# Two stacked LSTM layers with routed and spline networks: the low part of the state moved from GpSimd to VectorE, the tile gather over 128 rows

## Chip, cores and metric

The kernel runs on one core of a Trainium2 chip. The metric is device time in microseconds of one execution of the whole program, from inputs in HBM to the output in HBM; lower is better. Engines are named as the profile names them: PE is TensorE (PEld its weight loads), DVE is VectorE, ACT is ScalarE, POOL is GpSimd, SP is SyncE, which here only issues DMAs.

## What is computed

Input `x` has 16 sequences of 128 steps with 128 features. Each of two blocks runs an LSTM over its input and adds a per-token network of the LSTM's output to the input. Cut to what matters:

```python
def lstm(x, h0, Wx, Wh, b):                 # both layers, carried over 128 steps
    def step(carry, xw_t):
        prev_h, prev_c = carry
        i, f, o, g = split(xw_t + prev_h @ Wh, 4)
        next_c = sigmoid(f) * prev_c + sigmoid(i) * tanh(g)
        next_h = sigmoid(o) * tanh(next_c)
        return (next_h, next_c), next_h
    ...

def ffn0(xf):                               # of every token
    cluster_idx = argmax(calibrate(xf @ cluster_sigs.T))
    local_idx = argmax(calibrate(xf @ sigs.T) of that cluster)
    tile_idx = cluster_idx * 8 + local_idx  # one of 64 tiles
    comp = tanh(gelu(xf @ compress_w1 + compress_b1) @ compress_w2 + compress_b2)
    hh = relu(comp . spline_w1[tile_idx] + spline_b1[tile_idx])
    mag = hh . spline_w2[tile_idx] + spline_b2[tile_idx]
    return layernorm(xf + mag * directions[tile_idx] * output_scale)

def ffn1(x):                                # 64 units with 16 inner relus each
    s = x @ Win + bin_
    return ((relu(s[..., None] * W1 + b1) * W2).sum(-1) + b2) @ Wout + bout

x = x + ffn0(lstm(x, cond, ...L0))
x = x + ffn1(lstm(x, cond, ...L1))
```

## The kernel before

The 128 time steps are cut into 16 chunks of 8 steps, so a chunk has 8 x 16 = 128 tokens. The program is written out as 20 rounds (`ROUNDS`, line 41); in round r layer 0 runs chunk r, the token network of layer 0 treats chunk r - 1, layer 1 runs chunk r - 2 (two half-steps late), and the last network treats chunks r - 3 and r - 4. Each round has 16 half-steps: even ones are a step of layer 0, odd ones a step of layer 1. Every engine has one instruction stream in program order, written by hand in this pattern; semaphores join them. Nothing reorders the work: what comes when is set by tables such as `ROUTE_AT`, `SPLINE_AT` and `INNER_AT` (lines 49 to 53), which put one piece of the token networks into slot 0, 1, 2 or 3 of a half-step.

One step of an LSTM layer goes around four engines. PE multiplies the previous state with the recurrent weights into PSUM (`h_part`, line 475). The state is held as two fp16 parts, `h_high` and `h_low`, and the weights as three bf16 parts: 12 products with the high part (wait on `part_ready[l][0]`), then 8 with the low part (wait on `part_ready[l][1]`), line 497. ACT takes the tanh of all four gates (`gates`, line 701). DVE forms `mixed` (line 929: three products of the gates with one another) and the new cell state (line 936, also called `gates`, since it is kept in that tile). ACT takes its tanh (`cell_tanh`, line 705). Then two engines form the state from `mixed` and `cell_tanh`: DVE the product rounded to fp16 (`h_high`, line 942), POOL the product in fp32 (`h_now`, line 390) and, after it, the difference of the two, rounded to fp16 (`h_low`, line 393):

```python
nc.vector.tensor_tensor(h_high..., mixed[l][:, 0], cell_tanh[l][:, :], ALU.mult)   # DVE, L942
nc.gpsimd.tensor_tensor(h_now..., mixed[l][:, 0], cell_tanh[l][:, :], ALU.mult)    # POOL, L390
nc.gpsimd.tensor_tensor(h_low..., h_now[l][:, :], h_high..., ALU.subtract)         # POOL, L393
```

DVE's order in a half-step is: `mixed`, slot 0, cell state, slot 1, `h_high`, slots 2 and 3; then the same for the other layer. The slots hold the route steps (`calibrate`, `first_of_largest`, lines 961 to 1020), the spline and norm steps (`spline_step`, line 1034), the sums `inner` (line 1031) and `o_tok` (line 1088); in rounds 0 and 1 also the set-up (`set_up`, line 852).

POOL's order in a round is: the pair `h_now`, `h_low` of every half-step, and between these `one_hot` of the chosen tile at half-step 7 (line 411), `x1_keep` at 8, `x_beta` at 10 and `rstd` at 11 (line 418), each behind its own waits.

The tile's row is fetched as a product: PE turns the one-hot (line 618), ACT copies it as `one_hot_t` (line 746), and PE multiplies it with the table of 64 rows and 193 columns, which is held in three bf16 parts, in three products over 64 rows (`gather`, line 530). The bias of the compression is added to the scores by a product over 3 rows (line 563).

Of the kernel before, what the change touches and what calls it, by code (L numbers as in the profile page):

```python
# [7 lines left out]
ALU = mybir.AluOpType  # L8
ACT = mybir.ActivationFunctionType
# [6 lines left out]
STEPS = 8  # L16
# [107 lines left out]
def build(nc, io, out):  # L124
    with ExitStack() as ctx:
# [17 lines left out]
        biasb = sb("biasb", [3, CH], BF16)  # L143
# [3 lines left out]
        ones3 = sb("ones3", [3, TOK], BF16)  # L147
# [25 lines left out]
        table = sb("table", [NT, C_ALL])  # L173
        table_r = sb("table_r", [NT, C_ALL])
        tableb = sb("tableb", [NT, 3, C_ALL], BF16)
# [40 lines left out]
        one_hot_t = sb("one_hot_t", [NT, TOK], BF16)  # L216
# [100 lines left out]
        def _(sp):  # L317
# [19 lines left out]
            sp.dma_start(table[:, C_W1:C_B1], io["L0_ffn_spline_w1"].rearrange("n i g -> n (i g)")).then_inc(w_table, 16)  # L337
            sp.dma_start(table[:, C_B1:C_W2], io["L0_ffn_spline_b1"]).then_inc(w_table, 16)
            sp.dma_start(table[:, C_W2:C_B2], io["L0_ffn_spline_w2"].rearrange("n g o -> n (g o)")).then_inc(w_table, 16)
            sp.dma_start(table[:, C_B2:C_DIR], io["L0_ffn_spline_b2"]).then_inc(w_table, 16)  # L340
            sp.dma_start(table[:, C_DIR:C_ALL], io["L0_ffn_directions"]).then_inc(w_table, 16)
# [29 lines left out]
        def _(pool):  # L371
# [7 lines left out]
            nc.gpsimd.memset(ones3[:, :], 1.0).then_inc(const_ready, 1)  # L379
            nc.gpsimd.memset(ones1[:, :], 1.0).then_inc(const_ready, 1)  # L380
            nc.gpsimd.memset(one_hot[:, :], 0.0).then_inc(const_ready, 1)
# [4 lines left out]
            def low_part(l, c, s):  # L386

                now, p = slice(s * B, (s + 1) * B), c.parity
                pool.wait_ge(tanh_ready[l], c.count(STEPS, s + 1))
                nc.gpsimd.tensor_tensor(h_now[l][:, :], mixed[l][:, 0], cell_tanh[l][:, :], ALU.mult).then_inc(h_ready[l], 1)  # L390
                pool.wait_ge(part_ready[l][0], c.count(STEPS, s + 1))
                pool.wait_ge(h_ready[l], c.count(STEPS, s + 1))
                nc.gpsimd.tensor_tensor(h_low[l][p][:, now], h_now[l][:, :], h_high[l][p][:, now],  # L393
                                        ALU.subtract).then_inc(part_ready[l][1], 1)

            def fill(r, half, after):
                p = r.parity
                c, cx = r - 1, r - 2
# [747 lines left out]
```

## Time and profile before

| | us |
|---|---|
| median of 3 runs (358.9 to 359.51) | 359.2 |
| the profiled execution's own time | 362.4 |
| its span, first to last instruction | 360.6 |

The profiled execution is 3.2 us above the median, and 1.8 us of its time lie around the span. Its profile has 15203 instructions. A row of the timeline gives the start from the span's start, the duration, engine, line, operation, what is written and read, the sizes, and in brackets how long the engine stood idle before and whose semaphore ended that. Busy time on DVE can overlap: an instruction may start before the one ahead of it has ended, so the distance between two starts is what an instruction costs in its stream, not its duration.

### The profile page before, as it was taken

To read this page: it belongs to the slowest core of one execution; us is meant where nothing else is said; L and a number is where in the kernel's file an instruction comes from. 1 tells how busy PE (TensorE), PEld (TensorE's weight loads), DVE (VectorE), ACT (ScalarE), POOL (GpSimd) and SP (SyncE) were. 2 spreads that over 40 slices of the span, in tenths; PEclk is the share of its full clock that TensorE was granted. 3 is DMA by queue.
4 is the path that set the end of the run, shared out by engine and by line. 5 is a ranking of instruction groups with operands and counts; after the bars stand their busy time and mean duration, and the time that the engine had idled before them with its cause. 6 is when DMAs were issued, how large, how long until landed. Compare 5 with 4: busy or idle time off the path is not lost.

```text
span 360.6 us, 15203 instructions
## 1 busy us (share of the span) xinstructions
PE 303.3 (84%) x5743; PEld 258.5 (72%) x5743; DVE 272.8 (76%) x1576; ACT 201.0 (56%) x859; POOL 144.3 (40%) x608
## 2 busy tenths in 40 slices
PE   5456889999899999999999999998999999765541
PEld 4344678878797878787888888787978887654431
DVE  3468677788888888878888888888888888776353
ACT  3423344466666666665666565666665665644343
POOL 2142325353535354444445354535353444422220
DMA  3300000000000000000000000000000000000000
GB/s 87 88 13 4 9 3 9 4 9 5 12 9 2 16 6 16 5 16 2 19 4 17 2 18 4 17 4 9 10 5 17 9 5 9 4 10 0 10 3 15
DMA packets 7858, 4.55 MB, mean 13 GB/s; under 512 B 2639, under 2 KB 7272, under 8 KB 7784
## 3 DMA queue, kind: packets, MB, share of 16 engines
q1 hardware_dynamic: 7624, 3.31, 3.4%
q8 instruction: 45, 0.74, 0.9%
q10 hardware_dynamic: 160, 0.27, 0.2%
q14 instruction: 29, 0.24, 0.2%
HBM read 2.52 MB, written 1.05 MB: 10 GB/s over the span
## 4 chain that ended last, share of the span: by engine, by line
DVE 38%; PE 31%; ACT 16%; issue 6%; POOL 6%; SPq 2%; DMA 1%; ACTq 0%; DVEq 0%; POOLq 0%
PE pre L497 19%; DVE mixed L929 9%; DVE gates L936 6%; ACT cell_tanh L705 5%; PE pre L473 5%; ACT gates L701 5%; DVE h_high L942 4%; DVE inner L1031 3%; ACT relus L713 2%; PE ps_a L512 2%; ACT pre L696 2%; POOL rstd L418 2%; DVE gate_v L977 2%; DVE seg L973 1%; DVE seg L969 1%
## 5 line engine op out<-in xcount | busy, mean ns | idle before, releaser
L497 PEld LDWEIGHTS pre<-h_high,whb 128*128 128x128 bf16 x3048 | 117.4, 108 | 60.0 <-DVE h_high L942 47.9
L497 PE MATMUL pre<-h_high,whb 128*128 128x16 f16 x3048 | 127.3, 177 | 28.6 <-DVE h_high L942 26.3
L390 POOL TENSOR_TENSOR h_now<-mixed,cell_tanh 128x16 f32<-128x16 f32 x256 | 57.0, 223 | 157.6 <-ACT cell_tanh L705 157.1
L497 PE MATMUL pre<-h_low,whb 128*128 128x16 f16 x2032 | 95.0, 176 | 8.3 <-POOL h_low L393 8.2
L705 ACT ACTIVATE cell_tanh<-gates 128x16 f32<-128x16 f32 x256 | 55.0, 215 | 80.1 <-DVE gates L936 73.8
L473 PE MATMUL pre<-x_t,wx 128*128 128x128 f32 x256 | 95.6, 485 | 1.0 <-ACT wx L671 0.6
L929 DVE SCALAR_TENSOR_TENSOR mixed<-gates 128x48 f32<-128x48 f32 x256 | 57.1, 223 | 47.9 <-ACT gates L701 43.4
L701 ACT ACTIVATE gates<-pre 128x64 f32<-128x64 f32 x256 | 55.6, 217 | 61.3 <-PE pre L497 56.0
L497 PEld LDWEIGHTS pre<-h_low,whb 128*128 128x128 bf16 x2032 | 75.2, 105 | 14.5 <-POOL h_low L393 9.7
L393 POOL TENSOR_TENSOR h_low<-h_now,h_high 128x16 f16<-128x16 f32 x256 | 57.6, 225 | 36.9 <-POOL h_now L390 0.4
L473 PEld LDWEIGHTS pre<-x_t,wx 128*128 128x128 f32 x256 | 63.7, 313 | 1.4 <-issue 0.7
L713 ACT ACTIVATE relus<-s,kb,kw 128x128 f32<-128x128 f32 x128 | 60.8, 482 | 0.0
L942 DVE TENSOR_TENSOR h_high<-mixed,cell_tanh 128x16 f16<-128x16 f32 x256 | 45.5, 178 | 16.1 <-ACT cell_tanh L705 10.4
L936 DVE SCALAR_TENSOR_TENSOR gates<-mixed 128x16 f32<-128x16 f32 x256 | 47.9, 187 | 5.8
L1031 DVE SCALAR_TENSOR_TENSOR inner<-relus,kw,inner 128x128 f32<-128x128 f32 x112 | 39.1, 349 | 1.0
L696 ACT ACTIVATE pre<-bias_q 128x256 f32<-128x256 f32 x62 | 22.7, 368 | 0.0
L587 PE MATMUL ps_d<-wout,inner 128*128 128x128 f32 x32 | 12.1, 483 | 4.5 <-DVE inner L1031 4.5
L587 PEld LDWEIGHTS ps_d<-wout,inner 128*128 128x128 f32 x32 | 8.1, 314 | 4.8 <-DVE inner L1031 4.8
L418 POOL TENSOR_TENSOR rstd<-var_eps,minus_half 128x1 f32<-128x1 f32 x16 | 8.8, 549 | 6.8 <-DVE var_eps L1063 6.8
L530 PE MATMUL ps_c<-tableb,one_hot_t 64*128 64x193 bf16 x48 | 10.6, 356 | 0.5 <-ACT one_hot_t L746 0.5
L524 PE MATMUL ps_d<-h_high,win2b 128*128 128x128 f16 x48 | 7.7, 299 | 0.8 <-DVE o_tok L1088 0.8
L618 PE MATMUL ps_b<-identb,one_hot 128*128 128x128 bf16 x16 | 4.2, 265 | 4.9 <-POOL one_hot L411 4.9
(162 smaller groups left out, 305.8 us busy)
## 6 DMA issues: line engine op xcount, KB each, us to landing
x_tok<-in_x SPq DMA_DIRECT2D x16, 64.0 KB
out_x<-o_tok SPq DMA_DIRECT2D x16, 64.0 KB
wh<-in_L_cond_Wh SPq DMA_DIRECT2D x2, 256.0 KB, 3.2
wx<-in_L_cond_Wx ACTq DMA_DIRECT2D x1, 256.0 KB, 3.6
wx<-in_L_cond_Wx SPq DMA_DIRECT2D x1, 256.0 KB, 4.1
beta<-in_L_ffn_norm_beta SPq DMA_DIRECT2D x1, 64.0 KB, 3.1
gamma<-in_L_ffn_norm_gamma SPq DMA_DIRECT2D x1, 64.0 KB, 3.7
win<-in_L_ffn_Win SPq DMA_DIRECT2D x2, 32.0 KB
```

Source lines behind the costliest of these rows:

```text
L390: nc.gpsimd.tensor_tensor(h_now[l][:, :], mixed[l][:, 0], cell_tanh[l][:, :], ALU.mult).then_inc(h_ready[l], 1)
L393: nc.gpsimd.tensor_tensor(h_low[l][p][:, now], h_now[l][:, :], h_high[l][p][:, now], ALU.subtract).then_inc(part_ready[l][1], 1)
L473: pe.matmul(bank, wx[l][:, g * D:(g + 1) * D], src[:, :], start=False, stop=False, skip_group_check=True)
L497: mm = pe.matmul(pre[l][p][:, q, s], whb[l][:, wp, g * D:(g + 1) * D], h_part_of(l, was, part, before), start=False, stop=True, skip_group ...
L696: nc.scalar.activation(pre[l][p][:, at].rearrange("d q s b -> d q (s b)"), bias_q[:, l, at].unsqueeze(2).to_broadcast([D, 2, TOK]), ACT.Id ...
L701: nc.scalar.activation(gates[l][:, IFO:IFO + 4], pre[l][c.parity][:, :, s], ACT.Tanh).then_inc(gates_ready[l], 1)
L705: nc.scalar.activation(cell_tanh[l][:, :], gates[l][:, CELL], ACT.Tanh, scale=0.5).then_inc(tanh_ready[l], 1)
L713: nc.scalar.activation(relus[:, j, :], s1[:, :], ACT.Relu, bias=kb1[:, j:j + 1], scale=kw1[:, j:j + 1]).then_inc(relus_ready, 1)
L929: nc.vector.scalar_tensor_tensor(out=mixed[l][:, :], in0=gates[l][:, IFO:IFO + 3], scalar=1.0, in1=gates[l][:, OPEN:CELL + 1:4], op0=ALU.a ...
L936: nc.vector.scalar_tensor_tensor(out=gates[l][:, CELL], in0=mixed[l][:, 2], scalar=0.5, in1=mixed[l][:, 1], op0=ALU.mult, op1=ALU.add).the ...
L942: nc.vector.tensor_tensor(h_high[l][c.parity][:, s * B:(s + 1) * B], mixed[l][:, 0], cell_tanh[l][:, :], ALU.mult).then_inc(part_ready[l][ ...
L1031: nc.vector.scalar_tensor_tensor(out=inner[:, :], in0=relus[:, j, :], scalar=kw2[:, j:j + 1], in1=inner[:, :], op0=ALU.mult, op1=ALU.add). ...
```

## The change

The pair `h_now`, `h_low` goes from POOL's stream to DVE's, directly behind `h_high`, in front of slots 2 and 3. The one-hot is written twice, side by side, so that its transposition fills 128 rows; the table is loaded twice, and its first part lies in rows 0 to 63 and its second part in rows 64 to 127 of one operand, the third part in a second operand whose lower rows are zero, so that the gather is two products over 128 rows instead of three over 64. The bias product and the ones it is multiplied with get 128 rows, zero beyond the third. `o_tok` waits for `x1_keep` in every round instead of the first alone. PE and ACT wait for 16 of POOL's constants at the start instead of 24. Cut to its core:

```diff
             nc.gpsimd.memset(ones3[:, :], 1.0).then_inc(const_ready, 1)
+            nc.gpsimd.memset(biasb[:, :], 0.0).then_inc(const_ready, 1)
+            nc.gpsimd.memset(tableb[:, 1], 0.0).then_inc(const_ready, 1)
             nc.gpsimd.memset(ones1[:, :], 1.0).then_inc(const_ready, 1)
-            nc.gpsimd.memset(one_hot[:, :], 0.0).then_inc(const_ready, 1)
...
-                nc.gpsimd.tensor_tensor(h_now[l][:, :], mixed[l][:, 0], cell_tanh[l][:, :], ALU.mult).then_inc(h_ready[l], 1)
-                pool.wait_ge(part_ready[l][0], c.count(STEPS, s + 1))
-                pool.wait_ge(h_ready[l], c.count(STEPS, s + 1))
-                nc.gpsimd.tensor_tensor(h_low[l][p][:, now], h_now[l][:, :], h_high[l][p][:, now],
-                                        ALU.subtract).then_inc(part_ready[l][1], 1)
...
-                    nc.gpsimd.tensor_tensor(
-                        one_hot[:, 0:NT].rearrange("p (c j) -> p c j", c=NC),
...
+                    for copy in range(2):
+                        hot = nc.gpsimd.tensor_tensor(
+                            one_hot[:, NT * copy:NT * copy + NT].rearrange("p (c j) -> p c j", c=NC),
...
+                    hot.then_inc(one_hot_ready, 1)
...
-            pe.wait_ge(const_ready, 8 + 2 * KNOTS)
+            pe.wait_ge(const_ready, 1-1 + 2 * KNOTS)
...
-                return pe.matmul(ps_c[:, 0:C_ALL], one_hot_t[:, :], tableb[:, wp, :], start=(wp == 0), stop=(wp == 2),
+                return pe.matmul(ps_c[:, 0:C_ALL], one_hot_t[:, :], tableb[:, wp, :], start=(wp == 0), stop=(wp == 1),
...
+            for half in range(2):
+                at = slice(NT * half, NT * half + NT)
+                sp.dma_start(table[at, C_W1:C_B1], io["L0_ffn_spline_w1"].rearrange("n i g -> n (i g)")).then_inc(w_table, 16)
...
+            def lstm_h_now(l, c, s):
+
+                nc.vector.tensor_tensor(h_now[l][:, :], mixed[l][:, 0], cell_tanh[l][:, :], ALU.mult).then_inc(h_ready[l], 1)
+
+            def lstm_low(l, c, s):
+
+                now, p = slice(s * B, (s + 1) * B), c.parity
+                dve.wait_ge(part_ready[l][0], c.count(STEPS, s + 1))
+                dve.wait_ge(h_ready[l], c.count(STEPS, s + 1))
+                nc.vector.tensor_tensor(h_low[l][p][:, now], h_now[l][:, :], h_high[l][p][:, now],
+                                        ALU.subtract).then_inc(part_ready[l][1], 1)
...
-                    if c2.first:
-                        dve.wait_ge(x1_kept, 1)
+                    dve.wait_ge(x1_kept, c2.count(1, 1))
...
                         lstm_h(l, c, step_)
+                        lstm_h_now(l, c, step_)
+                        lstm_low(l, c, step_)
                     fill(r, half, 2)
                     fill(r, half, 3)
```

On DVE, in half-step 3 of a round, the order before is this (`ranks`, `rank_m` and `in_cluster` are route steps):

```order
L929 SCALAR_TENSOR_TENSOR mixed<-gates 128x48 [waits gates_ready1]
L985 TENSOR_REDUCE gate_m<-gate_v 128x1 [waits route]
L936 SCALAR_TENSOR_TENSOR gates<-mixed 128x16 [waits mixed_ready1]
L987 SCALAR_TENSOR_TENSOR ranks<-gate_v,gate_m,rank 128x8 [waits route]
L942 TENSOR_TENSOR h_high_1<-mixed,cell_tanh 128x16 [waits tanh_ready1]
L990 TENSOR_REDUCE rank_m<-ranks 128x1 [waits route]
L992 TENSOR_SCALAR in_cluster<-rank,rank_m 128x8 [waits route]
L929 SCALAR_TENSOR_TENSOR mixed<-gates 128x48 [waits gates_ready0]
```

Between `h_high` and the next `mixed` stand the two route steps alone. With the change the same piece of DVE's stream reads as follows; line numbers below `lstm_h` have moved by 12:

```order
L929 SCALAR_TENSOR_TENSOR mixed<-gates 128x48 [waits gates_ready1]
L997 TENSOR_REDUCE gate_m<-gate_v 128x1 [waits route]
L936 SCALAR_TENSOR_TENSOR gates<-mixed 128x16 [waits mixed_ready1]
L999 SCALAR_TENSOR_TENSOR ranks<-gate_v,gate_m,rank 128x8 [waits route]
L942 TENSOR_TENSOR h_high_1<-mixed,cell_tanh 128x16 [waits tanh_ready1]
L947 TENSOR_TENSOR h_now<-mixed,cell_tanh 128x16
L954 TENSOR_TENSOR h_low_1<-h_now,h_high_1 128x16 [waits h_ready1,part0_ready1]
L1002 TENSOR_REDUCE rank_m<-ranks 128x1 [waits route]
L1004 TENSOR_SCALAR in_cluster<-rank,rank_m 128x8 [waits route]
L929 SCALAR_TENSOR_TENSOR mixed<-gates 128x48 [waits gates_ready0]
```

Two instructions have come between `h_high` and the route step `rank_m`; the second waits for two semaphores that DVE itself raises.

On POOL, around `rstd` at half-step 11, the order before is this:

```order
L390 TENSOR_TENSOR h_now<-mixed,cell_tanh 128x16 [waits tanh_ready0]
L393 TENSOR_TENSOR h_low_1<-h_now,h_high_1 128x16 [waits h_ready0,part0_ready0]
L434 TENSOR_TENSOR x_beta<-x_tok,beta 128x128 [waits x1_ready,x_loaded1]
L418 TENSOR_TENSOR rstd<-var_eps,minus_half 128x1 [waits norm_step]
L390 TENSOR_TENSOR h_now<-mixed,cell_tanh 128x16 [waits tanh_ready1]
L393 TENSOR_TENSOR h_low_1<-h_now,h_high_1 128x16 [waits h_ready1,part0_ready1]
L390 TENSOR_TENSOR h_now<-mixed,cell_tanh 128x16 [waits tanh_ready0]
L393 TENSOR_TENSOR h_low_1<-h_now,h_high_1 128x16 [waits h_ready0,part0_ready0]
```

The pairs of the recurrence stand before and behind `rstd`. With the change, from `x_keep` to the next round's one-hot, POOL's order is this:

```order
L422 TENSOR_TENSOR x_keep<-x_tok,ffn_const 128x128 [waits x1_ready,o_ready]
L430 TENSOR_TENSOR x_beta<-x_tok,beta 128x128 [waits x1_ready,x_loaded1]
L414 TENSOR_TENSOR rstd<-var_eps,minus_half 128x1 [waits norm_step]
L406 TENSOR_TENSOR one_hot<-in_cluster,in_local 128x64 [waits one_hot_ps_ready,route]
L406 TENSOR_TENSOR one_hot<-in_cluster,in_local 128x64
```

The pairs are gone, `rstd` has nothing of the recurrence behind it, and the one-hot is written twice.

## Rows read from the trace of the kernel before

**Rows 1.** The page, part 1: busy us (share of the span) x instructions.

```profile
PE 303.3 (84%) x5743; PEld 258.5 (72%) x5743; DVE 272.8 (76%) x1576; ACT 201.0 (56%) x859; POOL 144.3 (40%) x608
```

**Rows 2.** Windows: the middle, and one round; columns in the first line.

```profile
core 0: us, PE busy (x) PEld busy (x) DVE busy (x) ACT busy (x) POOL busy (x), PEclk, DMA share, GB/s
51.34:312.13 260.79, 245.25 (x4847) 213.39 (x4844) 216.57 (x1285) 161.58 (x712) 119.51 (x492) 1.00 0.03 9
179.38:198.53 19.15, 18.23 (x358) 15.88 (x358) 16.04 (x96) 12.12 (x54) 8.69 (x37) 1.00 0.04 10
```

**Rows 3.** The page, part 4: chain that ended last, by engine.

```profile
DVE 38%; PE 31%; ACT 16%; issue 6%; POOL 6%; SPq 2%; DMA 1%; ACTq 0%; DVEq 0%; POOLq 0%
```

**Rows 4.** DVE's timeline, half-step 3: start us, us, instruction, [idle before].

```profile
183.09 0.20 DVE L929 SCALAR_TENSOR_TENSOR mixed<-gates 128x48 f32<-128x48 f32 x1
...
183.32 0.17 DVE L936 SCALAR_TENSOR_TENSOR gates<-mixed 128x16 f32<-128x16 f32 x1
...
183.78 0.17 DVE L942 TENSOR_TENSOR h_high<-mixed,cell_tanh 128x16 f16<-128x16 f32 x1
183.87 0.15 DVE L990 TENSOR_REDUCE rank_m<-ranks 128x1 f32<-128x8 f32 x1
184.06 0.23 DVE L992 TENSOR_SCALAR in_cluster<-rank,rank_m 128x8 f32<-128x8 f32 x1
184.20 0.27 DVE L929 SCALAR_TENSOR_TENSOR mixed<-gates 128x48 f32<-128x48 f32 x1
```

**Rows 5.** POOL's timeline in the same half-step.

```profile
183.82 0.22 POOL L390 TENSOR_TENSOR h_now<-mixed,cell_tanh 128x16 f32<-128x16 f32 x1 [0.63 <-ACT cell_tanh L705]
184.19 0.22 POOL L393 TENSOR_TENSOR h_low<-h_now,h_high 128x16 f16<-128x16 f32 x1
```

**Rows 6.** The page, part 5: groups, count, busy us, mean ns, idle before.

```profile
L390 POOL TENSOR_TENSOR h_now<-mixed,cell_tanh 128x16 f32<-128x16 f32 x256 | 57.0, 223 | 157.6 <-ACT cell_tanh L705 157.1
...
L393 POOL TENSOR_TENSOR h_low<-h_now,h_high 128x16 f16<-128x16 f32 x256 | 57.6, 225 | 36.9 <-POOL h_now L390 0.4
...
L942 DVE TENSOR_TENSOR h_high<-mixed,cell_tanh 128x16 f16<-128x16 f32 x256 | 45.5, 178 | 16.1 <-ACT cell_tanh L705 10.4
...
L530 PE MATMUL ps_c<-tableb,one_hot_t 64*128 64x193 bf16 x48 | 10.6, 356 | 0.5 <-ACT one_hot_t L746 0.5
```

**Rows 7.** DVE's timeline, half-step 13: `gates` behind one wait.

```profile
195.17 0.21 DVE L929 SCALAR_TENSOR_TENSOR mixed<-gates 128x48 f32<-128x48 f32 x1 [0.47 <-ACT gates L701]
195.42 0.18 DVE L936 SCALAR_TENSOR_TENSOR gates<-mixed 128x16 f32<-128x16 f32 x1
```

**Rows 8.** DVE's timeline, half-step 11: `gates` behind two waits.

```profile
192.41 0.21 DVE L929 SCALAR_TENSOR_TENSOR mixed<-gates 128x48 f32<-128x48 f32 x1
192.72 0.27 DVE L936 SCALAR_TENSOR_TENSOR gates<-mixed 128x16 f32<-128x16 f32 x1
```

**Rows 9.** Waits in the round: who waited for whom, us, times, longest.

```profile
DVE mixed L929 <- ACT gates L701: 1.8, 5, 0.5
```

**Rows 10.** DVE's timeline, end of half-step 4.

```profile
185.06 0.25 DVE L966 SCALAR_TENSOR_TENSOR away<-picked,kpos 128x64 f32<-128x64 f32 x1
185.38 0.27 DVE L929 SCALAR_TENSOR_TENSOR mixed<-gates 128x48 f32<-128x48 f32 x1
```

**Rows 11.** Timeline of POOL and PE behind `rstd`.

```profile
193.35 0.55 POOL L418 TENSOR_TENSOR rstd<-var_eps,minus_half 128x1 f32<-128x1 f32 x1 [0.39 <-DVE var_eps L1063]
...
193.86 0.22 POOL L390 TENSOR_TENSOR h_now<-mixed,cell_tanh 128x16 f32<-128x16 f32 x1
...
194.50 0.38 PE L497 MATMUL pre<-h_low,whb 128*128 128x16 f16 x8 [0.51 <-POOL h_low L393]
```

**Rows 12.** Timeline of POOL and PE at the one-hot.

```profile
188.10 0.29 POOL L411 TENSOR_TENSOR one_hot<-in_cluster,in_local 128x64 bf16<-128x64 f32 x1 [0.28 <-DVE in_local L992]
...
188.54 0.26 PE L618 MATMUL ps_b<-identb,one_hot 128*128 128x128 bf16 x1 [0.28 <-POOL one_hot L411]
```

**Rows 13.** Timeline: SP's last weight load, PE's first use of them.

```profile
20.86 0.45 SPq L352 DMA_DIRECT2D bout<-in_L_ffn_bout  x1
...
30.28 0.28 PEld L569 LDWEIGHTS ps_d<-wout,kb 64*128 64x128 f32 x1
```

## What the change is predicted to do

> **What bounds the kernel now.** I first read the busy shares [rows 1]. PE is in use for 84% of the span and DVE for 76%, while POOL, from which the change takes work, is in use for 40%. These shares mix a start and an end, in which only one LSTM layer runs, with a long middle in which both run. So I next cut out the middle and one of its rounds [rows 2]. A round takes 19.15 us there, the middle is 260.79 us, hence 13.6 rounds. Inside the round DVE is busy for 16.04 us (84%) and PE for 18.23 us (95%, at a granted clock of 1.00, the 2.4 GHz level). Both are close to full. The chain that ended last says which of the two matters more [rows 3]: 38% of it is DVE, 31% PE, only 6% POOL.
>
> A round has 16 half-steps, each 1.20 us long on average, alternating between the layers. The DVE rows of one half-step [rows 4] show what such a half consists of: `mixed` at 183.09, `gates` (the new cell state) at 183.32, then the round trip to ScalarE for the tanh, `h_high` at 183.78, route work, and the other layer's `mixed` at 184.20. That is 1.11 us in which DVE has nothing to wait for except the tanh. Two things are to be seen in these rows. Starts are closer together than durations where two instructions don't depend on each other: `rank_m` starts 0.09 after `h_high`, which itself takes 0.17. And DVE executes in program order, so whatever is put behind `h_high` pushes the other layer's `mixed` back.
>
> POOL works beside that [rows 5]: `h_now` starts 0.04 after `h_high` and `h_low` ends at 184.41, 0.63 after the start of `h_high`. These two are what the change moves to DVE, 256 times each [rows 6].
>
> **The change, part by part.**
>
> *Two more DVE instructions per half-step.* `h_now` is an instruction of the same kind and size as `h_high`, which has a mean of 178 ns on DVE and 223 on POOL [rows 6]. It depends on nothing that `h_high` does not already have, so it starts 0.09 after it. `h_low` needs both results; the order rows show two waits in front of it. What such a wait costs DVE has two prices here. A `gates` with one wait on the instruction before it starts 0.25 after a `mixed` that takes 0.21, so a gap of 0.04 [rows 7]. Where a second semaphore is waited for, the same pair stands 0.31 apart, a gap of 0.10 [rows 8]. I take the second, since `h_low` waits for two semaphores. Then, counted from the start of `h_high`: `h_now` at 0.09, its end at 0.27, `h_low` at 0.37, and the next instruction, which does not depend on it, at 0.46 instead of 0.09. The price is **0.37 us per half-step**. From below it is 0.30 (gap 0.04 and the shortest spacing); from above 0.41, with the 0.15 that POOL leaves between the end of `h_now` (184.04) and the start of `h_low` (184.19) [rows 5].
>
> A rule of the Trainium skill speaks to the wait: VectorE: DVE Perf Modes, section The DRAIN you can't avoid, says that a semaphore after every one of a chain of Vector instructions costs nothing extra. By it the sum would be the one with the lower price, worked out among the rivals below.
>
> *What the round can give back.* 16 x 0.37 = 5.9 us would be added if DVE were never idle. Against it stand three terms.
> (a) In the round DVE stands idle before `mixed` for 1.8 us in five places [rows 9]. The work that was added uses this up. The largest, 0.47 us, stands before the `mixed` at 195.17 [rows 7].
> (b) Some waits don't show as idle since an earlier instruction is still finishing: `mixed` starts 0.32 after `away` at 185.38, against 0.14 after an instruction of this length elsewhere (184.06 to 184.20) [rows 4, 10]. I count three such places with 0.1 to 0.2 each, 0.4 to 0.5 us.
> (c) `gates` took 0.27 at 192.72 while POOL was at work, 0.18 at 195.42 while it was not [rows 7, 8], and `mixed` at 184.20 took 0.27 against 0.20 at 183.09 [rows 4]. Where that delays the next instruction, it goes away with POOL's work: 0.2 to 0.3 us a round, as an estimate from these pairs.
> Together 2.5 us, so a round grows by 5.9 - 2.5 = **3.4 us**, to 22.5. PE's 18.23 us fit into that, so PE doesn't set the round.
>
> *`h_low` itself.* It now ends 0.37 + 0.18 = 0.55 after the start of `h_high` instead of 0.63, so PE's second group of products comes no later. Its worst wait for `h_low` goes away altogether: `rstd` occupies POOL for 0.55 us at 193.35, `h_now` stands behind it, and PE waits 0.51 us for `h_low` [rows 11]. This is the stall that makes the 0.47 of (a), so it is not counted twice. After it, DVE's own order is what is late there.
>
> *One-hot twice.* A second POOL instruction of 0.29 us comes before the one-hot is announced. PE's transposition of it, which already starts late (idle 0.28 before it), moves by as much [rows 12], and the products of the next half-step behind it on PE's queue too. I cost it at nothing: the `mixed` that needs those products comes two half-steps after the `h_high` that feeds them, and DVE now reaches it 2 x 0.37 = 0.74 us later. Without that cover it would be 16 x 0.29 = 4.6 us. The mirrored half of `one_hot_t` costs ScalarE no more elements per row.
>
> *Gather and bias over 128 rows.* 16 products of 356 ns [rows 6] fall away between a transposition and ScalarE's copy of the spline row; DVE reaches the first user of that row later than now, so nothing is gained, at most 16 x 0.36 = 5.7 us if that chain led. The bias product keeps its count. The added wait on `x1_kept` stands in front of `o_tok`, within the tanh round trip; POOL has long done `x1_keep`. Five more table loads stand on SP's queue in front of the second network's weights, at some 0.6 us each: the last of these is issued at 20.86 and would be at 23.9; its first user runs on PE at 30.28 [rows 13]. Nothing.
>
> *Start and end.* There one layer runs, DVE waits for `gates` in most steps, and 0.37 fits; only a few steps full of set-up or route work are longer. I put down 1 us.
>
> **Sum.** 13.6 x 3.4 = 46 us, and 1 us for start and end. Against the profiled execution's own 362.4 us that gives 409; that execution lies 3.2 us over the median of 359.2. So the median to be expected is 359.2 + 46 = **405 us** after rounding the last term away.
>
> **Rivals.**
>
> *The step costs less (390 us).* If the own wait costs only the gap of 0.04, a half-step gains 0.30: 16 x 0.30 = 4.8, less 2.5, is 2.3 a round, 31 us in all. For it: rows 7. Against it: `h_low` has two waits, as in rows 8. Chance 0.20.
>
> *The idle time is not used up (425 us).* The waits of (a) and (b) could re-form: a later `h_high` means later products and later `gates`, and the layer's loop stretches with DVE's. Then only some 1 us is given back: 4.9 x 13.6 = 67 us, 426. Against it: from `h_high` to the same layer's next `mixed` DVE now has two extra 0.37, so the products have more time than before. The doubled one-hot on the path, 4.6 us over the forecast (410), is a small form of it. Chance 0.13.
>
> *Faster (350 us).* The stall behind `rstd` (0.47 a round) and the slowing by POOL (0.3) go, and the two new instructions fit into DVE's gaps. 0.77 x 13.6 = 10 us less. This decides at 2.5 / 16 = 0.16 us per half-step: if what the step adds is below it, the round doesn't grow. For it: DVE is 16% idle in the round and one instruction on it is shorter than on POOL. Against it: even two instructions with no wait between them add 2 x 0.09 = 0.18. Chance 0.03. The Trainium skill, GPSIMD Engine Reference, section 4.1 Engine selection, names VectorE for elementwise work on a tile, with GpSimd about half as fast for two inputs; by it the move is a gain. The trace agrees on the direction for one instruction alone, 178 against 223 ns, but the ratio here is 1.25.
>
> *The change leaves the time where it is.* If the two instructions were not on DVE's queue behind `h_high` in each half-step, nothing would move; the order rows show them there. Chance 0.02.
>
> **How the numbers follow.** The forecast's own case has a chance of 0.62, with a spread of some 8 us for (a) to (c) and the gap. The range should hold 8 in 10: I take 389 to 421, which takes in the cheaper step and part of the case in which idle time re-forms, and leaves out the rest of that case and everything up to 388. About 0.2% is what a measurement of this kernel can tell from no change. Faster by more than that: 0.03. Within it: 0.02. Slower: 0.95, the sum of the forecast and the first two rivals.
>
> **What would show it.** In the profile of the changed kernel: a round near 22.5 us; DVE busy over 85% in the middle, with `mixed` hardly waiting for `gates`; `h_now` 0.09 and `h_low` 0.37 after `h_high`; PE's share of the middle falling from 94% to about 80%; POOL near 10%, with no wait of PE for `h_low` behind `rstd`; `mixed` and `gates` on DVE shorter. The prediction is wrong if the round is under 20 us, if the next instruction behind `h_low` starts less than 0.3 us later than it did behind `h_high`, or if PE or ScalarE still end most of the waits in the middle.

## The result and the profile after

The changed kernel takes 400.1 us (median, 399.6 to 400.4) against 359.3 us of the kernel before in the same comparison: 1.114 of its time, interval 1.112 to 1.116. The forecast was 405 in a range of 389 to 421. The profiled execution took 399.63 us with a span of 397.8, so the span grew by 37.2 us; the medians differ by 40.9, as the profiled execution of before lay 3.2 us above its median and the one of the change 0.5 below.

The page's busy shares, which answer to [rows 1]:

```profile
PE 308.5 (78%) x5727; PEld 250.0 (63%) x5727; DVE 320.5 (81%) x2090; ACT 187.1 (47%) x859; POOL 36.8 (9%) x113
```

POOL has little left, DVE has 48 us more. Windows of the same middle stretch and of one round, as [rows 2]:

```profile
core 0: us, PE busy (x) PEld busy (x) DVE busy (x) ACT busy (x) POOL busy (x), PEclk, DMA share, GB/s
53.07:349.46 296.39, 253.94 (x4830) 206.18 (x4827) 254.73 (x1721) 147.86 (x711) 28.58 (x70) 1.00 0.03 8
198.47:220.18 21.71, 18.94 (x363) 15.35 (x360) 18.84 (x128) 11.12 (x54) 2.04 (x5) 1.00 0.03 9
```

The middle, 260.79 us before, is 296.39 now: 35.6 of the 37.2 us are here. The start grew by 1.7 us, the end not. DVE is busy for 86% of the middle and 87% of the round (18.84 of 21.71), little more than its 83 and 84% before, and yet it is the bound, as the waits below show. DVE's timeline of half-step 3 comes first, to be held against [rows 4]:

```profile
202.76 0.20 DVE L929 SCALAR_TENSOR_TENSOR mixed<-gates 128x48 f32<-128x48 f32 x1
...
202.99 0.18 DVE L936 SCALAR_TENSOR_TENSOR gates<-mixed 128x16 f32<-128x16 f32 x1
...
203.45 0.18 DVE L942 TENSOR_TENSOR h_high<-mixed,cell_tanh 128x16 f16<-128x16 f32 x1
203.54 0.17 DVE L947 TENSOR_TENSOR h_now<-mixed,cell_tanh 128x16 f32<-128x16 f32 x1
203.81 0.17 DVE L954 TENSOR_TENSOR h_low<-h_now,h_high 128x16 f16<-128x16 f32 x1
203.91 0.15 DVE L1002 TENSOR_REDUCE rank_m<-ranks 128x1 f32<-128x8 f32 x1
204.09 0.23 DVE L1004 TENSOR_SCALAR in_cluster<-rank,rank_m 128x8 f32<-128x8 f32 x1
204.23 0.20 DVE L929 SCALAR_TENSOR_TENSOR mixed<-gates 128x48 f32<-128x48 f32 x1
```

From `mixed` to `mixed` it takes 1.47 us instead of 1.11. `h_now` starts 0.09 after `h_high`, `h_low` 0.27 after that, and the route step 0.10 after `h_low`; before, the route step stood 0.09 behind `h_high`. The added distance is 0.46 - 0.09 = 0.37 us here; the pair's medians over the run (0.092, 0.272 and 0.093, less the 0.092 of this place before) give 0.365. The waits of the round, which answer to [rows 9], say who waits for whom now:

```profile
ACT cell_tanh L697 <- DVE gates L936: 10.1, 16, 1.1
PEld pre L489 <- DVE h_high L942: 5.4, 12, 0.7
...
PE pre L489 <- DVE h_high L942: 2.0, 8, 0.5
...
DVE h_high L942 <- ACT cell_tanh L697: 0.3, 1, 0.3
```

`mixed` no longer waits for `gates` at all: that row, 1.8 us in five places before, is gone. This view has one wait of DVE for another engine left, 0.3 us, while PE waits for `h_high` and ACT for the cell state, both from DVE. DVE is not busy for 2.9 us of the round (21.71 - 18.84). Summed over its timeline, 1.7 of them are the 0.1 between `h_now`'s end and `h_low`'s start, 16 times, and 0.6 stand in front of `h_high`, in waits for the tanh of which only the one of 0.3 is long enough for the view. What stands ahead of `h_low` is distance inside DVE's own stream: the instructions behind it start after it, in program order. And the groups, as [rows 6]:

```profile
L489 PE MATMUL pre<-h_low,whb 128*128 128x16 f16 x2032 | 96.9, 177 | 0.0
...
L954 DVE TENSOR_TENSOR h_low<-h_now,h_high 128x16 f16<-128x16 f32 x256 | 46.0, 180 | 26.6
...
L929 DVE SCALAR_TENSOR_TENSOR mixed<-gates 128x48 f32<-128x48 f32 x256 | 52.2, 204 | 11.8 <-ACT gates L693 11.5
...
L942 DVE TENSOR_TENSOR h_high<-mixed,cell_tanh 128x16 f16<-128x16 f32 x256 | 46.4, 181 | 15.8 <-ACT cell_tanh L697 10.5
...
L947 DVE TENSOR_TENSOR h_now<-mixed,cell_tanh 128x16 f32<-128x16 f32 x256 | 43.1, 168 | 0.0
```

The same groups on the page of the kernel before:

```profile
L497 PE MATMUL pre<-h_low,whb 128*128 128x16 f16 x2032 | 95.0, 176 | 8.3 <-POOL h_low L393 8.2
...
L929 DVE SCALAR_TENSOR_TENSOR mixed<-gates 128x48 f32<-128x48 f32 x256 | 57.1, 223 | 47.9 <-ACT gates L701 43.4
```

PE waited 8.3 us ahead of the low products; that is 0.0 now. `mixed` waits 11.8 us in all, outside the steady rounds, against 47.9 before, and it takes 204 ns on average instead of 223.

Where the time sits is best seen half-step by half-step. The distance from one `mixed` to the next on DVE, in ns, each the median of rounds 3 to 14, worked out from the starts in DVE's timeline:

```
half-step      0    1    2    3    4    5    6    7    8    9   10   11   12   13   14   15    sum
before      1213 1226 1267 1109 1185 1123 1109  944 1187 1382 1274  975 1797 1146  958 1249  19144
changed     1150 1548 1580 1475 1314 1368 1234 1367 1282 1514 1414 1210 1505 1441 1149 1152  21703
difference   -63 +322 +313 +366 +129 +245 +125 +423  +95 +132 +140 +235 -292 +295 +191  -97  +2559
```

Sixteen times 0.365 would be 5.8 us. Half-steps 1, 2, 3 and 7 pay nearly all of it or more; 0, 8, 12 and 15, those that stood idle for `gates`, pay little or become shorter. About 3.3 us are given back. 13.6 rounds of about 2.6 us make the 35.6 us of the middle.

Where in a half-step they are given back is seen when the same medians are taken piece by piece and added up over the 16 half-steps, in us:

```
           mixed to gates   gates to h_high   h_high to next mixed
before          4.58              7.84               6.74
changed         4.17              7.52              10.02
```

Behind `h_high`, where the pair was put, a round grows by 3.3 us and not 5.8, so 2.5 are given back there. The other 0.7 lies between `mixed` and `h_high`, where nothing was added: the same instructions follow each other more closely.

### The profile page after: what moved, and what is told of

Same layout as the page of the kernel before. It is cut to its first block, busy times and chain, and to the rows that moved or that the text cites. A ratio compares the mean times of both kernels' runs of the same rounds, so it can differ in the third digit from the quotient of the medians.

```text
span 397.8 us, 15196 instructions
## 1 busy us (share of the span) xinstructions
PE 308.5 (78%) x5727; PEld 250.0 (63%) x5727; DVE 320.5 (81%) x2090; ACT 187.1 (47%) x859; POOL 36.8 (9%) x113
## 4 chain that ended last, share of the span: by engine, by line
issue 75%; DVE 8%; POOL 7%; ACT 3%; PE 3%; SPq 2%; DMA 1%; POOLq 0%; ACTq 0%; DVEq 0%
PE pre L489 3%; POOL rstd L414 2%; POOL x_beta L430 2%; POOL one_hot L406 2%; POOL x_keep L422 2%; DVE mixed L929 1%; DVE h_high L942 1%; ACT relus L705 1%; ACT cell_tanh L697 1%; DMA gamma<-in_L_ffn_norm_gamma 1%; DVE inner L1043 1%; DVE gates L936 1%; ACT gates L693 1%; DVE h_low L954 0%; DVE h_now L947 0%
## 5 line engine op out<-in xcount | busy, mean ns | idle before, releaser
L489 PEld LDWEIGHTS pre<-h_high,whb 128*128 128x128 bf16 x3048 | 103.9, 106 | 115.2 <-DVE h_high L942 112.3
L489 PE MATMUL pre<-h_high,whb 128*128 128x16 f16 x3048 | 125.4, 176 | 61.0 <-DVE h_high L942 59.4
L489 PE MATMUL pre<-h_low,whb 128*128 128x16 f16 x2032 | 96.9, 177 | 0.0
L954 DVE TENSOR_TENSOR h_low<-h_now,h_high 128x16 f16<-128x16 f32 x256 | 46.0, 180 | 26.6
L693 ACT ACTIVATE gates<-pre 128x64 f32<-128x64 f32 x256 | 53.6, 210 | 29.2 <-PE pre L489 26.8
L929 DVE SCALAR_TENSOR_TENSOR mixed<-gates 128x48 f32<-128x48 f32 x256 | 52.2, 204 | 11.8 <-ACT gates L693 11.5
L936 DVE SCALAR_TENSOR_TENSOR gates<-mixed 128x16 f32<-128x16 f32 x256 | 46.3, 181 | 5.9
L947 DVE TENSOR_TENSOR h_now<-mixed,cell_tanh 128x16 f32<-128x16 f32 x256 | 43.1, 168 | 0.0
L406 POOL TENSOR_TENSOR one_hot<-in_cluster,in_local 128x64 bf16<-128x64 f32 x32 | 8.7, 294 | 239.6 <-DVE in_local L1004 239.6
L610 PEld LDWEIGHTS ps_b<-identb,one_hot 128*128 128x128 bf16 x16 | 1.7, 104 | 12.6 <-issue 12.6
```

What stands on the lines that cost most here:

```text
L489: mm = pe.matmul(pre[l][p][:, q, s], whb[l][:, wp, g * D:(g + 1) * D], h_part_of(l, was, part, before), start=False, stop=True, skip_group ...
L693: nc.scalar.activation(gates[l][:, IFO:IFO + 4], pre[l][c.parity][:, :, s], ACT.Tanh).then_inc(gates_ready[l], 1)
L929: nc.vector.scalar_tensor_tensor(out=mixed[l][:, :], in0=gates[l][:, IFO:IFO + 3], scalar=1.0, in1=gates[l][:, OPEN:CELL + 1:4], op0=ALU.a ...
L936: nc.vector.scalar_tensor_tensor(out=gates[l][:, CELL], in0=mixed[l][:, 2], scalar=0.5, in1=mixed[l][:, 1], op0=ALU.mult, op1=ALU.add).the ...
L947: nc.vector.tensor_tensor(h_now[l][:, :], mixed[l][:, 0], cell_tanh[l][:, :], ALU.mult).then_inc(h_ready[l], 1)
L954: nc.vector.tensor_tensor(h_low[l][p][:, now], h_now[l][:, :], h_high[l][p][:, now], ALU.subtract).then_inc(part_ready[l][1], 1)
```

## The experiments

**Which part of the change costs the time.** First the pair back on GpSimd with all the rest of the change (`e1_gather_only`), then the pair alone on VectorE in the kernel before (`e2_move_only`):

```diff
# e1, against the change
-                        lstm_h_now(l, c, step_)
-                        lstm_low(l, c, step_)
...
+                    if c.real:
+                        low_part(l, c, step_)
# e2, against before
-                    if c.real:
-                        low_part(l, c, step_)
...
+                        lstm_h_now(l, c, step_)
+                        lstm_low(l, c, step_)
```

Expected of `e1_gather_only`:

> The change with the pair of the state (fp32 product and difference) put back on GpSimd; one-hot twice, gather over 128 rows in two products, bias over 128 rows, five more table loads stay. Theory (the whole time is the pair on VectorE): within 1 us of the kernel before, 358.5 to 360.5. Rival 1 (the doubled one-hot lies on the path): 16 x 0.29 = 4.6 us more, about 364. Rival 2 (the product that falls away was on the path): up to 5.7 us less, 354 to 358.

Expected of `e2_move_only`:

> The kernel before with the pair on VectorE, directly behind the fp16 product, and nothing else of the change (but for the wait on the kept rows, which goes with it). Theory: all of the added time, 398 to 401, with a round of 21.5 to 21.7 us in the middle. Rival (the gather and the one-hot share in it): 395 or less, or 404 or more.

Measured: `e1_gather_only` 1.0031 of before (1.0017 to 1.0046), 361.5 us beside 360.7; `e2_move_only` 1.1118 (1.1098 to 1.1138), 400.4 us. The move alone makes all of the change's time. The chain that ended last, by engine, from the page of `e2_move_only` (part 4):

```profile
DVE 72%; issue 10%; ACT 9%; PE 5%; SPq 2%; DVEq 1%; DMA 1%; ACTq 0%; POOL 0%
```

DVE's share was 38% before [rows 3]. (In the changed kernel's own page this part is of no use: there the chain goes back through POOL, which idles for most of each round, and 75% of it is called issue.) The gather over 128 rows, with its doubled one-hot and table loads, costs about 1 us: not nothing, as I had put down, but neither the 4.6 us lost nor the 5.7 won of its bounds. Its middle is as long as before (260.87 us from round 2 to round 15); 0.4 us of it lie at the start.

**What the two waits of `h_low` cost.** VectorE finishes `h_high` ahead of `h_now`, so one of the two semaphores can be left out:

```diff
             def lstm_low(l, c, s):
-                dve.wait_ge(part_ready[l][0], c.count(STEPS, s + 1))
                 dve.wait_ge(h_ready[l], c.count(STEPS, s + 1))
```

> The change, but the difference waits for one semaphore (that of the fp32 product, which VectorE finishes after the fp16 one) instead of two. Theory (VectorE's stream is the bound and the second wait costs it 0.07 us in every half-step): difference starts 0.20 instead of 0.27 after the fp32 product, a round is 16 x 0.07 = 1.1 us shorter, 15 us in all: 384 to 387. Rival 1 (a semaphore costs nothing extra in a chain of Vector instructions): 400, no change. Rival 2 (something else ends the half-steps): spacing shorter, time nearly the same, 396 to 400.

Measured: 382.35 us, 1.0616 of before (1.0594 to 1.0639). DVE's timeline:

```profile
195.84 0.17 DVE L942 TENSOR_TENSOR h_high<-mixed,cell_tanh 128x16 f16<-128x16 f32 x1
195.93 0.17 DVE L947 TENSOR_TENSOR h_now<-mixed,cell_tanh 128x16 f32<-128x16 f32 x1
196.14 0.18 DVE L953 TENSOR_TENSOR h_low<-h_now,h_high 128x16 f16<-128x16 f32 x1
```

`h_low` starts 0.21 after `h_now` instead of 0.27, and with the median spacings of 0.20 and 0.27 this is 0.07 us, 256 times: 18 us, which is the whole difference to the change's 400. The theory had 384 to 387, as it counted the middle alone; start and end are 1.4 us shorter too. The page has 14940 instructions instead of 15196, 256 fewer: the second wait is an instruction of its own in front of each `h_low`. So a second semaphore has a price in a stream that leads, and here it is paid in full. The Trainium skill, VectorE: DVE Perf Modes, section The DRAIN you can't avoid, has it that a semaphore behind every instruction of a Vector chain costs nothing extra; for the second semaphore in front of one instruction the run shows 18 us.

**Whether GpSimd's presence slowed VectorE.** The forecast gave back 0.2 to 0.3 us a round for that. Two GpSimd instructions of the same size, on spare tiles that nobody reads, were put beside the change, timed as the old pair was:

```diff
+                pool.wait_ge(tanh_ready[l], c.count(STEPS, s + 1))
+                nc.gpsimd.tensor_tensor(spare[:, :], fixed[:, :], fixed[:, :], ALU.mult).then_inc(spare_ready, 1)
+                pool.wait_ge(part_ready[l][0], c.count(STEPS, s + 1))
...
+                nc.gpsimd.tensor_tensor(spare_low[:, :], spare[:, :], fixed[:, :], ALU.subtract).then_inc(spare_ready, 1)
```

> The change with two GpSimd instructions of the same size put back in every half-step, on constant data into a spare tile, so that only their presence beside VectorE is tested. Theory (GpSimd's instructions slow those of VectorE that run at the same time): the two short VectorE instructions between gates and tanh get longer by some 0.02 to 0.05 us on average, 0.3 to 0.6 us a round, 404 to 408. Rival (they don't disturb each other; the time given back came from waits alone): 399 to 401.

Measured: 400.97 us, 1.1132 of before (1.1112 to 1.1152), no longer by ratio than the change with its 1.1136. Its groups by line:

```profile
L402 POOL TENSOR_TENSOR spare_low<-spare,fixed 128x16 f16<-128x16 f32 x256 | 63.4, 247 | 36.7 <-POOL spare L399 0.6
L399 POOL TENSOR_TENSOR spare<-fixed 128x16 f32<-128x16 f32 x256 | 61.2, 239 | 178.7 <-ACT cell_tanh L716 176.7
...
L948 DVE SCALAR_TENSOR_TENSOR mixed<-gates 128x48 f32<-128x48 f32 x256 | 52.6, 205 | 11.5 <-ACT gates L712 11.3
...
L955 DVE SCALAR_TENSOR_TENSOR gates<-mixed 128x16 f32<-128x16 f32 x256 | 45.2, 176 | 5.9
```

On average `mixed` has 205 ns and `gates` 176, where the change without them has 204 and 181, while GpSimd's two take 239 and 247 ns, against 223 and 225 in [rows 6]. So in the changed kernel the presence of such a pair costs nothing that these runs can tell; 0.2% of the time, 0.8 us, would be 0.06 us in each of 13.6 rounds.

What GpSimd's pair cost the kernel before is not shown by this run, as the pair meets VectorE's instructions at other moments in it. Before, POOL's `h_low` started 0.01 ahead of the other layer's `mixed` (184.19 and 184.20 in [rows 4, 5]). Here two more VectorE instructions stand in front of `mixed`. The timelines show that the order of the two starts matters. The medians of `mixed` over rounds 3 to 14 are 267, 270, 270 and 261 ns in half-steps 4, 5, 7 and 9 of the kernel before, where POOL's `h_low` starts 0.01 to 0.02 us ahead of it, and `mixed` then ends 0.06 us after `h_low`. With the change they are 201 to 205. In `e14_pair_full` (below) POOL's pair is missing in half-steps 2, 3 and 7; its `mixed` of half-step 4, behind the missing pair of 3:

```profile
188.72 0.20 DVE L935 SCALAR_TENSOR_TENSOR mixed<-gates 128x48 f32<-128x48 f32 x1
```

That is 0.20 again, while in half-steps 5 and 7, where POOL still has the pair of the half-step before, `mixed` keeps its 0.27. In `e9_pool_beside` `mixed` starts some 0.03 ahead of GpSimd's second instruction in half-steps 0, 1, 8, 9 and 15; there it keeps its 0.20, and GpSimd's takes 0.25. Only in 5, 7 and 13 is `mixed` longer than with the change, 225, 238 and 226 ns. So of these instructions the one that comes second is drawn out, and the long `mixed` of [rows 4] was a cost of GpSimd's work, as the forecast read it.

The changed kernel has the same where GpSimd still works, around half-step 7. POOL's timeline, then DVE's:

```profile
208.58 0.55 POOL L406 TENSOR_TENSOR one_hot<-in_cluster,in_local 128x64 bf16<-128x64 f32 x2 [15.38 <-DVE in_local L1004]
209.08 0.47 POOL L422 TENSOR_TENSOR x_keep<-x_tok,ffn_const 128x128 f32<-128x128 f32 x1
```

```profile
208.86 0.30 DVE L942 TENSOR_TENSOR h_high<-mixed,cell_tanh 128x16 f16<-128x16 f32 x1
209.08 0.16 DVE L947 TENSOR_TENSOR h_now<-mixed,cell_tanh 128x16 f32<-128x16 f32 x1
209.34 0.25 DVE L954 TENSOR_TENSOR h_low<-h_now,h_high 128x16 f16<-128x16 f32 x1
```

`h_high` takes 0.30 instead of 0.18 and ends just after the one-hots (209.16 and 209.13), and `h_low` takes 0.25 instead of 0.17 and ends just after `x_keep` (209.59 and 209.55). `h_now` so starts 0.22 behind `h_high` and the next `mixed` 0.17 behind `h_low`, instead of 0.09 each, and half-step 7 pays more than the price of the pair in the table above. Not everything on GpSimd does this: beside `rstd`, one element per row, `mixed` takes 0.20 as elsewhere.

**How much VectorE's stream can take.** One and two more VectorE instructions behind every `h_high` of the kernel before, on constant data into spare tiles that nobody reads:

```diff
                         lstm_h(l, c, step_)
+                        extra()
```

Expected with one:

> The kernel before with one more VectorE instruction behind every fp16 product, of its size, on constant data into a spare tile; it waits for nothing and nobody waits for it, so VectorE's stream gets 0.09 us per half-step. Theory A (each half-step has its own slack; from the change's rounds: none in half-steps 3 and 7, 0.04 in 1 and 2, 0.06 in 13, over 0.1 elsewhere): 0.05 + 0.05 + 0.09 + 0.09 + 0.03 = 0.3 us a round, 4 us in all, 1.2% slower. Rival B (slack is shared by the round, up to 3.1 / 16 = 0.19 per half-step is free): same within 0.3%. Rival C (VectorE has no slack): 16 x 0.09 = 1.4 us a round, 20 us, 5% slower.

Expected with two:

> As the run before with two such instructions, 0.18 us per half-step. Theory A: 0.15 + 0.14 + 0.18 + 0.18 in half-steps 1, 2, 3, 7 and 0.07 + 0.06 + 0.12 + 0.01 in 5, 11, 13, 14 make 0.9 us a round, 12 us in all, 3.4% slower. Rival B: same within 0.5%. Rival C: 39 us, 11% slower.

Measured: 1.0192 (1.0165 to 1.0219) and 1.0366 (1.0353 to 1.0379). Neither free nor paid in full: 6.9 and 13.2 us by these ratios, where 16 x 0.09 and 16 x 0.18 in every round would be 20 and 39. Theory A had 4 and 12. The forecast's third rival had put a threshold of 0.16 us per half-step, below which added VectorE work is free; 0.09 is below it and costs 1.9%. So the slack of the round is not one sum that any half-step can draw on.

**Only one of the two moved.** The fp32 product on VectorE, the difference on GpSimd:

```diff
-                nc.gpsimd.tensor_tensor(h_now[l][:, :], mixed[l][:, 0], cell_tanh[l][:, :], ALU.mult).then_inc(h_ready[l], 1)
...
                         lstm_h(l, c, step_)
+                        lstm_h_now(l, c, step_)
```

> The kernel before with the fp32 product alone moved to VectorE, behind the fp16 one; the difference stays on GpSimd. VectorE's stream gets 0.09 us per half-step as in the run with one extra instruction, GpSimd has one instruction less in each. Theory: plus 4 us from VectorE, less up to 0.2 to 0.3 us a round (3 to 4 us) since less stands behind the reciprocal root on GpSimd: 359 to 363, within 1% of before either way. Rival (the difference comes later, as it now waits across two engines in turn, and TensorE waits for it): 365 or more, with TensorE's waits for it rising from 8 to over 20 us.

Measured: 359.9 us, 0.9991 (0.9981 to 1.0001). PE's group of the low products on the page:

```profile
L495 PE MATMUL pre<-h_low,whb 128*128 128x16 f16 x2032 | 95.0, 176 | 3.1 <-POOL h_low L391 3.0
```

PE's wait for `h_low` is 3.0 us instead of 8.2: a shorter queue behind `rstd` gives back what the 0.09 on VectorE costs. That both happen in this size fits, but was not taken apart further.

**Where it stands decides.** The pair on VectorE in chosen half-steps only, GpSimd keeping the others (`lstm_pair` is the change's two instructions and both waits, on a tile of its own, `h_now_d`):

```diff
+PAIR_AT = [0, 8, 15]        # e13; [2, 3, 7] in e14; [11] in e10; [0, 8, 11, 15] in e15
...
-                    if c.real:
+                    if c.real and half not in PAIR_AT:
                         low_part(l, c, step_)
...
                         lstm_h(l, c, step_)
+                        if half in PAIR_AT:
+                            lstm_pair(l, c, step_)
```

Three half-steps in which DVE waits for `gates`:

> The kernel before with the pair on VectorE in half-steps 0, 8 and 15 of a round, GpSimd keeping it in the other 13. Theory A (each half-step has its own slack, read from how much less than 0.36 each grew in the changed kernel: 0.42 in 0, 0.26 in 8, 0.45 in 15): 0 + 0.10 + 0 = 0.1 us a round, 1 us in all, 0.4% slower at most. Rival (the price of 0.36 is paid wherever it stands): 3 x 0.36 x 13.6 = 15 us, 4% slower.

Three in which it leads:

> The kernel before with the pair on VectorE in half-steps 2, 3 and 7, so as many as in the run beside it. Theory A (slack 0.05 in 2, none in 3 and 7): 0.31 + 0.36 + 0.36 = 1.0 us a round, 14 us in all, 3.9% slower. Rival (the slack of the round is shared, 3.1 us for 1.1 us of work): same within 1%.

Measured: 0.9947 (0.993 to 0.9964) and 1.0248 (1.0233 to 1.0263). The same work is a small gain in one place and 9 us in the other. In the first run half-steps 0, 8 and 15 themselves are as long as before (+0.00, +0.03 and -0.01 us); the gain sits in half-step 9, 0.18 shorter, where `gates` takes 0.17 us instead of 0.35. Before, POOL's `x_keep` ran beside that `gates`; with no pair of half-step 8 in front of it, it has ended by then. The size of the second was overrated (14 us): its DVE timeline at half-steps 7 and 8 shows why.

```profile
192.09 0.27 DVE L935 SCALAR_TENSOR_TENSOR mixed<-gates 128x48 f32<-128x48 f32 x1
...
192.86 0.17 DVE L948 TENSOR_TENSOR h_high<-mixed,cell_tanh 128x16 f16<-128x16 f32 x1
192.95 0.17 DVE L957 TENSOR_TENSOR h_now_d<-mixed,cell_tanh 128x16 f32<-128x16 f32 x1
193.22 0.17 DVE L960 TENSOR_TENSOR h_low<-h_now_d,h_high 128x16 f16<-128x16 f32 x1
193.31 0.20 DVE L935 SCALAR_TENSOR_TENSOR mixed<-gates 128x48 f32<-128x48 f32 x1
...
194.01 0.18 DVE L948 TENSOR_TENSOR h_high<-mixed,cell_tanh 128x16 f16<-128x16 f32 x1 [0.28 <-ACT cell_tanh L711]
194.13 0.21 DVE L935 SCALAR_TENSOR_TENSOR mixed<-gates 128x48 f32<-128x48 f32 x1
```

Half-step 7 (192.09 to 193.31) is 0.28 us longer than before, but the next, which waited for `gates` and took 1.19 us, takes 0.82. What one half-step loses, the next wait takes up here. So in these runs slack belongs to the stretch up to the next wait, not to a half-step.

**The stall behind `rstd`.** The pair on VectorE at half-step 11 alone, where GpSimd's `rstd` stands in front of it:

> The kernel before with the pair on VectorE in half-step 11 alone, where GpSimd's reciprocal root stands in front of it; GpSimd keeps the other 15. Theory (the stall behind the root costs the round time, and VectorE stands idle for 0.47 us just after, which takes up the 0.36): the difference comes 0.5 to 0.6 us sooner, VectorE's idle time of 0.47 at half-step 12 goes; 0.1 to 0.4 us a round, 0.4 to 1.5% faster. Rival (VectorE's stream leads there too): same or up to 5 us slower.

Measured: 352.6 us, 0.9787 (0.9775 to 0.98). The timeline behind `rstd`, to be held against [rows 11]:

```profile
188.49 0.18 DVE L947 TENSOR_TENSOR h_high<-mixed,cell_tanh 128x16 f16<-128x16 f32 x1
...
188.56 0.60 POOL L423 TENSOR_TENSOR rstd<-var_eps,minus_half 128x1 f32<-128x1 f32 x1 [0.39 <-DVE var_eps L1080]
...
188.85 0.17 DVE L959 TENSOR_TENSOR h_low<-h_now_d,h_high 128x16 f16<-128x16 f32 x1
...
189.14 0.36 PE L502 MATMUL pre<-h_low,whb 128*128 128x16 f16 x8
```

`h_low` starts on DVE at 188.85, while `rstd` still runs on POOL, and PE goes on at 189.14 without a wait. The chain that ended last, by engine, from the page (part 4):

```profile
PE 48%; DVE 31%; ACT 12%; issue 4%; SPq 2%; POOL 2%; DMA 1%; ACTq 0%; DVEq 0%; POOLq 0%
```

PE's group of the low products, from the page (part 5):

```profile
L502 PE MATMUL pre<-h_low,whb 128*128 128x16 f16 x2032 | 95.1, 176 | 0.8 <-POOL h_low L398 0.2
```

PE's idle time ahead of the low products falls from 8.3 us to 0.8, and the time falls by 7.9 us, 2.1% and more than the 0.4 to 1.5% expected. Half-steps 11 and 12 together are 0.33 us shorter in a round; as much again is won in others, above all 8 and 9, and was not taken apart. In the chain PE now stands first (48%, against 31% in [rows 3]). Leaving out one of the two waits in this place:

> The kernel with the pair on VectorE in half-step 11 alone, and the difference waiting for one semaphore instead of two. Theory (VectorE's stream still leads where it stands): 0.07 x 13.6 = 1 us less than with two, about 351.5, 2.3 to 2.6% faster than before. Rival (TensorE leads there now, 48% of the chain that ended last): the same 352.6.

Measured: 0.9788 (0.9773 to 0.9802), the same. There are 16 such pairs in the program, which at 0.07 each would be 1.1 us, 0.3%; none of it shows in the time. The number is the rival's, but its reason, that TensorE leads there, is not shown by it: half-step 11 is 0.07 shorter than in the run with two waits (1.25 against 1.32), and 12 is as long, so VectorE's stream did gain. It is lost elsewhere. In half-steps 4, 5 and 7 of rounds 3 to 14 `mixed` takes over 0.25 us in 33 of 36 cases, and in 8 of 36 in the run with two waits: `mixed` and POOL's `h_low` start within 0.02 us of each other there, and which of them is drawn out went the other way. Half-steps 4 and 5 are 0.04 longer each, 7 to 9 by 0.11 together. And with half-steps 0, 8 and 15 in addition:

> The kernel before with the pair on VectorE in half-steps 0, 8, 11 and 15. The run with 11 alone gave 0.9787 of before, the one with 0, 8 and 15 alone 0.9947. Theory A (the two gains come from different places): 0.973 to 0.976. Rival (with the stall behind the root gone the idle time in 15 and 0 is smaller, and the pair costs there): 0.979 to 0.985.

Measured: 0.9803 (0.979 to 0.9817), so the small gain of those three is not added; why was not taken apart. The pair at half-step 11 alone, with one wait or two, is the fastest of the versions run, faster than both kernels.

## Why the prediction came out as it did

- *The bound.* Right: VectorE's in-order stream. In the steady rounds `mixed` no longer waits for `gates`, and the move alone gives 1.112.
- *The price of a half-step, 0.37 us.* Right: 0.36 to 0.37. The choice between the two gaps (0.04 and 0.10) was the right one, and `e3_one_wait` shows what the other would have given: 382 us, below the 390 that the rival had for it, as its sum gave back too little, like the forecast's.
- *What the round gives back, 2.5 us.* This is the step that was mis-sized: 3.3 us. Behind `h_high`, where (a) and (b) stand, 2.5 us come back. (a), the 1.8 us of open idle time, went entirely: half-steps 0, 8, 12 and 15 give back 0.42 + 0.33 + 0.59 + 0.46 = 1.8 us there. What is left there, about 0.7, falls to (b), waits hidden under a running instruction, put at 0.4 to 0.5. (c), instructions drawn out by GpSimd's work, was put at 0.2 to 0.3 and is the term that missed most: from `mixed` to `h_high` a round is 0.7 us shorter. Of these, 0.4 lie between `mixed` and `gates`, most of them in half-steps 4, 5, 7 and 9, where `mixed` is no longer held up by `h_low`. The other 0.3, between `gates` and `h_high`, have no single cause: in half-step 9 `gates` falls from 0.35 to 0.18 us as `x_keep` no longer runs beside it, in 14 it is as long as before and `h_high` still follows 0.11 sooner. This split is worked out from the timelines, not measured apart, as a wait in one half-step can take up what the one before it lost. The errors of (b) and (c) add up; 0.8 us a round is 11 us in all. The middle grew by 35.6 us and not 46.
- *Start and end, 1 us.* 1.7 us, small.
- *One-hot and gather at nothing.* Missed by a little: 0.3%, 1 us, in `e1_gather_only`.
- *`h_low` and the stall behind `rstd`.* Right in kind: PE waits no more, and half-step 12 became 0.29 us shorter although 0.36 was added to it. Taken away without the rest, with the pair of half-step 11 alone, 2.1% are won, 7.9 us, where 0.47 a round would be 6.4.
- *The median.* The forecast added the growth of the span to the median. The profiled executions lay 3.2 us above the median before and 0.5 below it after, so that the medians differ by 40.9 and the spans by 37.2; this moved the result towards the forecast, by luck and not by its reasoning.
- *Signs named ahead.* DVE over 85% of the middle (86%), POOL near 10% (9.6%) and a shorter `mixed` and `gates` (223 to 204 and 187 to 181 ns) came; PE's share fell to 86%, not 80%. The round of 22.5 us is one of 21.7.

## What to carry to other kernels

On an engine that executes in order, an instruction costs the distance by which it moves the next start, not its duration or its engine's busy share; add it up stretch by stretch between the places where that engine waits, and look at what wait the stretch ends in. A small piece of work on an idle engine may be worth moving in the one place where something slow stands in front of it, and harmful in the other fifteen. A second semaphore in front of an instruction is worth removing where the stream leads. And where two engines start within a few hundredths of a microsecond of each other, look in the trace at which of them is drawn out: a small change elsewhere can turn that round, and so hide or feign a gain of its size.

## What the hardware showed that I had not expected

With two-input instructions on VectorE and GpSimd at the same time, the one that comes second is drawn out until shortly after the other's end, whichever it is. `mixed` takes 0.23 to 0.27 us instead of 0.20 when `h_low` on GpSimd starts 0.01 to 0.05 ahead of it in the kernel before, and ends 0.06 after it. In `e9_pool_beside` GpSimd's second instruction takes 0.25 instead of 0.22 when `mixed` starts 0.03 ahead. Within 0.015 us it goes either way: in `e10_pair_at_11` it is mostly GpSimd's that is drawn out, to 0.29, in half-steps 4, 5 and 7. And the second wait in front of one VectorE instruction costs 0.07 us each time, which came to 18 us, nearly half of what the change lost.
